# Sets attention: the weighed tails are added by VectorE on the values' bank, in place of a unit matrix on TensorE and a copy on ScalarE

## The chip, the cores and the metric

The kernel runs on one core of one Trainium2 chip. The metric is device time in microseconds for one execution, median of several runs. A core has TensorE (matrix products, its results land in banks of PSUM), VectorE, ScalarE and GpSimd (elementwise work) and queues that start DMAs. The engines run side by side, each in its own order, and meet only at semaphores.

## What is computed

A language model of two layers: token mixing, neighbourhood attention, a dense network, an attention over sets of tokens, a routed network of experts. Only the attention over sets matters here, with 16 sequences of 512 tokens, width 192 and 12 heads of 16:

```python
v = einsum('bhti,bhtj,eij->bhte', k, v0, Wv3) + bv
k_cum, v_cum = cumsum(k, axis=2), cumsum(v, axis=2)
K, V = slices of k_cum, v_cum over sets of 16, 32, ... 512 tokens
K_tail, V_tail = what the token's own block of 16 has summed up to it
att = softmax(concat([q . K (masked), q . K_tail]))
out = att[..., :-1] @ V + att[..., -1:] * V_tail
return out.transpose(...).reshape(B, T, C) @ Wproj.T
```

The change concerns the sum in the line that begins with `out`: the values of the sets, weighed, plus the tail, weighed.

## The kernel before

The stages follow each other. The one at hand is `sets_stage` (L1821). It handles one sequence at a time in a software pipeline over `STEPS`, s from -1 to 16 (the loop at L2122 on TensorE, and one like it on each engine). In step s TensorE prepares and projects the rows of sequence s+1 (`turn_rows`, `project`), builds the values and scores of sequence s (`repeat_keys`, `weigh`, `score`), and finishes sequence s-1 (`turn_probs`, `turn_sets`, `tails`, `values`, `project_out`). Fourteen steps, s from 1 to 14, hold all three kinds of work; step 15 prepares no sequence, step 16 only finishes one.

Three PSUM banks, `ring`, take the results of most of these steps in turn. `ring_table` writes down by hand in which order, and which engine empties each. A bank is claimed by TensorE (`claim`) once the use three places earlier has been emptied; the emptying engine counts up `act_out` (ScalarE) or `dve_out` (VectorE). So every engine's order is fixed, and an instruction that waits holds up all that is queued behind it on its engine.

The part that the change touches, for a sequence s-1, comes in two halves (`part` 0 and 1), both in step s:

- TensorE, `tails` (L2099): the weight of the tail of each head, spread over the head's rows.
- VectorE, `weigh_tails` (L2346): this bank times the running sums `v_sums`, written to `tail` in SBUF.
- TensorE, `values` (L2108, then L2110): four products of the sets' values with the probabilities into one bank, then a wait for `tail`, then a product of the unit matrix `idn` with `tail`, which adds it to the same bank.
- ScalarE, `copy_out` (the copy itself is at L2191, in `empty`): the bank to `out_t` in SBUF.
- TensorE, `project_out` (L2119): 16 products of `out_t` with the output weights into two banks; VectorE's `add` (L2361) puts them on the residual `H`.

Around them, in the order of each queue at the end of step s:

- TensorE: `values` 0, `tails` 1, `repeat_keys(s,5)`, `weigh(s,4)`, `score(s,3)`, `weigh(s,5)`, `repeat_keys(s+1,0)`, `values` 1, `project_out`; then step s+1: `turn_rows`, `turn_probs` 0, `repeat_keys(s+1,1)`, `weigh(s+1,0)`, a projection, `score(s+1,0)`, `turn_probs` 1 (L2080), whose second half claims the bank of the first scores.
- VectorE: `maxima(s,2)`, `denominators(s,1)` (L2342), `multiply(s,5)` (L2309), `weigh_tails` 1, `maxima(s,3)` (L2332, L2336), `denominators(s,2)`, `multiply_tails(s+1)` (L2323); then step s+1: `multiply(s+1,0)`, two `add` (L2361), `denominators(s,3)`, `sum_values(s)` (a scan at L2350, then `set_columns` from L1780 on), `multiply(s+1,1)`, `maxima(s+1,0)`.
- ScalarE: a projection's copy, `copy_out` 0, `scale_rows`, `exponentials(s,2)`, `copy_values` 1, `copy_out` 1, `exponentials(s,3)` (L2229); then step s+1.
- GpSimd scales the probabilities (`even`, L1989) as soon as each `denominators` is done.

Of the kernel before, what the change touches and what calls it, by code (L numbers as in the profile page):

```python
# [30 lines left out]
PAD = 32  # L31
# [1756 lines left out]
def ring_table():  # L1788

    order = []  # L1790
    for s in STEPS:
        x, v, o = 0 <= s + 1 < NB, 0 <= s < NB, 0 <= s - 1 < NB
        order += [("act", "x", s + 1, c) for c in range(2) if x]
        order += [("act", "probs", s - 1, 0, c) for c in range(2) if o]
        order += [("act", "proj", s + 1, V_A)] if x else []
        order += [("dve", "logits", s, 0, c) for c in range(2) if v]
        order += [("act", "probs", s - 1, 1, c) for c in range(2) if o]
        order += [("act", "proj", s + 1, K_A)] if x else []
        order += [("act", "probs", s - 1, 2, c) for c in range(2) if o]
        order += [("dve", "logits", s, 1, c) for c in range(2) if v]  # L1800
        order += [("act", "proj", s + 1, K_B)] if x else []
        order += [("act", "probs", s - 1, 3, c) for c in range(2) if o]
        order += [("act", "v_set", s - 1)] if o else []
        order += [("act", "proj", s + 1, Q_V_B)] if x else []
        order += [("dve", "tails", s - 1, 0)] if o else []
        order += [("dve", "logits", s, 2, c) for c in range(2) if v]
        order += [("act", "proj", s + 1, Q_A)] if x else []
        order += [("act", "values", s - 1, 0), ("dve", "tails", s - 1, 1)] if o else []
        order += [("dve", "logits", s, 3, c) for c in range(2) if v]
        order += [("act", "values", s - 1, 1)] if o else []  # L1810
        order += [("dve", "out", s - 1, c) for c in range(2) if o]
    emptied = {"act": 0, "dve": 0}
    numbers, owners = {}, []
    for number, use in enumerate(order):
        emptied[use[0]] += 1
        numbers[use[1:]] = number
        owners.append((use[0], emptied[use[0]]))
    return numbers, owners


def sets_stage(nc, H, idn, wqkv_t, wproj_t, wv_t, bv, const):  # L1821
# [10 lines left out]
    with ExitStack() as stage:  # L1832
# [62 lines left out]
        def is_out(*use):  # L1895

            return owners[number_of[use]][1]
# [45 lines left out]
        with nc.Block() as block:  # L1943
# [72 lines left out]
            def _(pe):  # L2016
# [85 lines left out]
                def values(s, part):  # L2102

                    pe.wait_ge(act_out, is_out("v_set", s))
                    to = claim("values", s, part)
                    for i in range(4):
                        pair = i if part == 0 else B_HEADS[i] // 2
                        pe.matmul(to[PAD * i:PAD * i + PAD, :], v_pair[:, part, PAD * i:PAD * i + PAD], probs_t[:, pair, :], start=True, stop=False)  # L2108
                    pe.wait_ge(dve_out, is_out("tails", s, part))
                    pe.matmul(to, idn[:, :], tail[:, part, :], start=False, stop=True).then_inc(filled, 1)  # L2110

                def project_out(s):
                    pe.wait_ge(act_out, is_out("values", s, 1))
                    for c in range(2):
                        to = claim("out", s, c)
                        for k in range(2):
                            tokens = slice(P * (2 * c + k), P * (2 * c + k) + P)
                            for part in range(2):
                                last = pe.matmul(to[:, D * k:D * k + D], out_t[:, part, tokens], wproj[:, part, :], start=(part == 0), stop=(part == 1))  # L2119
                        last.then_inc(filled, 1)  # L2120
# [58 lines left out]
            def _(act):  # L2179
# [9 lines left out]
                def empty(dst, src, *use):  # L2189
                    act.wait_ge(filled, is_filled(*use))  # L2190
                    act.activation(dst, src, ACT.Copy).then_inc(act_out, 1)  # L2191
# [43 lines left out]
                    act.wait_ge(v_scanned, s)  # L2235
                    act.activation(vT[:, part, :], v_ps[:, :], ACT.Identity, bias=bias[:, part:part + 1]).then_inc(v_out, 1)

                def copy_out(s, part):
                    empty(out_t[:, part, :], bank("values", s, part), "values", s, part)

                scale_rows(0)
                for s in STEPS:
                    x, v, o = has(s + 1), has(s), has(s - 1)
# [23 lines left out]
                        copy_values(s, 0)  # L2267
                    if x:
                        copy_projection(s + 1, Q_A)
                    if o:  # L2270
                        copy_out(s - 1, 0)
                    if has(s + 2):
                        scale_rows(s + 2)
                    if v:
                        exponentials(s, 2)
                        copy_values(s, 1)
                    if o:
                        copy_out(s - 1, 1)
                    if v:
                        exponentials(s, 3)  # L2280

# [1 line left out]
            def _(dve):  # L2283
# [60 lines left out]
                def weigh_tails(s, part):  # L2344
                    dve.wait_ge(filled, is_filled("tails", s, part))
                    dve.tensor_tensor(tail[:, part, :], bank("tails", s, part), v_sums[:, part, :], ALU.mult).then_inc(dve_out, 1)  # L2346

                def sum_values(s):
                    dve.wait_ge(v_out, 2 * s + 2)
                    dve.tensor_tensor_scan(v_sums[:, :, :].rearrange("p a t -> p (a t)"), going_on[:, :],  # L2350
# [13 lines left out]
                for s in STEPS:  # L2364
# [24 lines left out]
                    if v:  # L2389
                        maxima(s, 2)  # L2390
                        denominators(s, 1)
                        multiply(s, 5)
                    if o:
                        weigh_tails(s - 1, 1)
                    if v:
                        maxima(s, 3)
                        denominators(s, 2)
                    if x:
                        multiply_tails(s + 1)
# [638 lines left out]
```

## Time and profile before

| | us |
|---|---|
| median of 3 runs | 5131.32 (5129.75 to 5137.12) |
| the profiled execution | 5133.64 |
| its span, first to last instruction | 5131.7 |
| TensorE busy, whole span | 4128.1 (80%) |
| VectorE busy | 2810.5 (55%) |
| ScalarE busy | 2149.3 (42%) |
| GpSimd busy | 1234.8 (24%) |

The sets stage takes from about 3150 to 3905 us of the span. Busy shares over the whole span mix stages with different limits, so the stage has to be read by itself: the timeline of its engines over one step, in which each row gives the start, the duration, the engine, the line, what is written from what, how often, and in brackets how long the engine had been idle and for whom it waited. Where the count is over one, the duration is that of the whole group. Every matrix product in 32-bit floats stands as two matrix instructions in the trace. A step's order of work repeats itself, so one step can stand for the fourteen full ones.

### The profile page before, as it was taken

To read this page: it belongs to the slowest core of one execution; us is meant where nothing else is said; L and a number is where in the kernel's file an instruction comes from. 1 tells how busy PE (TensorE), PEld (TensorE's weight loads), DVE (VectorE), ACT (ScalarE), POOL (GpSimd) and SP (SyncE) were. 2 spreads that over 40 slices of the span, in tenths; PEclk is the share of its full clock that TensorE was granted. 3 is DMA by queue.
4 is the path that set the end of the run, shared out by engine and by line. 5 is a ranking of instruction groups with operands and counts; after the bars stand their busy time and mean duration, and the time that the engine had idled before them with its cause. 6 is when DMAs were issued, how large, how long until landed. Compare 5 with 4: busy or idle time off the path is not lost. (4 is left out here: it accounts for less than half of the span.)

```text
span 5131.7 us, 72239 instructions
## 1 busy us (share of the span) xinstructions
PE 4128.1 (80%) x20332; PEld 2059.9 (40%) x20332; DVE 2810.5 (55%) x4864; ACT 2149.3 (42%) x4488; POOL 1234.8 (24%) x1426
## 2 busy tenths in 40 slices
PE   4669999886699998848888797999994406999992
PEld 3323333333233333422666464444442104677662
DVE  3978888649788886451444232777777501111113
ACT  2536666535366665322666122656652101111110
POOL 5730000007300000020222000222212274444430
PEclk8879999998799999955999898999996658999996
DMA  6632222106322221000111102544440003433345
GB/s 82 181 115 79 79 74 80 37 1 184 112 81 77 77 80 34 0 7 2 25 25 25 34 0 46 91 84 79 79 84 28 27 0 82 107 102 100 105 103 161
DMA packets 412754, 354.95 MB, mean 69 GB/s; under 512 B 68157, under 2 KB 370192, under 8 KB 412624
## 3 DMA queue, kind: packets, MB, share of 16 engines
q1 hardware_dynamic: 381648, 309.24, 23.4%
q0 software_dynamic: 22528, 37.85, 3.6%
q10 hardware_dynamic: 8448, 6.29, 0.4%
q8 instruction: 62, 1.02, 0.1%
q14 instruction: 68, 0.56, 0.0%
HBM read 246.46 MB, written 105.55 MB: 69 GB/s over the span
## 5 line engine op out<-in xcount | busy, mean ns | idle before, releaser
L796 DVE TENSOR_REDUCE att_neg_max<-att_s_ps 128x1 f32<-128x512 f32 x1536 | 995.2, 685 | 195.7 <-PE att_s_ps L610 188.7
L738 ACT ACTIVATE att_probs<-att_st_ps 128x1024 f32<-128x1024 f32 x768 | 750.2, 1016 | 404.3 <-PE att_st_ps L673 404.3
L610 PE MATMUL att_s_ps<-main_H 96*128 96x512 bf16 x1536 | 556.1, 395 | 97.4 <-DVE att_neg_max L796 62.4
L673 PE MATMUL att_st_ps<-main_H 99*128 99x512 bf16 x1536 | 460.5, 382 | 13.2 <-DMA main_H<-att_max_rows 6.5
L2566 PE MATMUL slots_hid_ps<-slots_xT,slots_w 96*128 96x512 f32 x960 | 420.3, 594 | 0.0
L654 PE MATMUL att_o_ps<-att_probs,att_v_sb 128*32 128x512 f32 x3072 | 409.5, 605 | 1.4 <-ACT att_probs L738 1.4
L2603 ACT ACTIVATE slots_hid<-slots_hid_ps 128x512 f32<-128x512 f32 x240 | 143.3, 597 | 617.1 <-PE slots_hid_ps L2566 617.1
L610 PEld LDWEIGHTS att_s_ps<-main_H 96*128 96x128 bf16 x1536 | 132.9, 97 | 609.6 <-DVE att_neg_max L796 510.1
L2577 PE MATMUL slots_out_ps<-slots_w,slots_hid 128*128 128x192 f32 x1920 | 318.7, 326 | 1.3 <-DVE slots_y L2627 1.3
L2577 PEld LDWEIGHTS slots_out_ps<-slots_w,slots_hid 128*128 128x128 f32 x1920 | 311.1, 190 | 2.0 <-issue 2.0
L771 POOL CAST att_max_parts<-att_neg_max 128x16 bf16<-128x16 f32 x96 | 18.9, 196 | 1214.6 <-DVE att_neg_max L796 1214.6
L2619 DVE TENSOR_SCALAR slots_xT<-slots_turned_ps,experts_gamma_beta 96x512 f32<-96x512 f32 x80 | 61.0, 802 | 416.1 <-PE slots_turned_ps L2554 416.1
L2309 DVE TENSOR_TENSOR sets_outer<-sets_rep_ps,sets_v_rep 128x2048 f32<-128x2048 f32 x96 | 218.7, 2278 | 88.9 <-PE sets_rep_ps L2048 78.5
L2566 PEld LDWEIGHTS slots_hid_ps<-slots_xT,slots_w 96*128 96x128 f32 x960 | 182.0, 191 | 212.3 <-issue 212.3
L913 PE MATMUL dense_out_ps<-dense_staged,tok_wf 128*128 128x512 f32 x576 | 250.6, 598 | 16.0 <-ACT dense_staged L900 16.0
L2229 ACT ACTIVATE sets_probs<-sets_logits,sets_less_high 128x17 f32<-128x17 f32 (+3 forms) x768 | 239.4, 319 | 0.0
L473 PE MATMUL proj_v_ps<-tok_wv,proj_staged 128*128 128x384 f32 x256 | 128.9, 664 | 115.4 <-DVE proj_v_sb L507 115.4
L2523 POOL DMA_INDIRECT y_rows<-slots_y,slots_index_out x160 | 156.4, 978 | 206.7 <-DVE slots_y L2627 170.2
L1989 POOL TENSOR_TENSOR sets_probs<-sets_probs,sets_recip 128x204 f32<-128x204 f32 (+1 forms) x64 | 106.1, 1657 | 381.7 <-DVE sets_recip L2342 381.7
L673 PEld LDWEIGHTS att_st_ps<-main_H 99*128 99x128 bf16 x1536 | 137.2, 98 | 120.8 <-ACT att_probs L738 33.0
L2627 DVE COPY slots_y<-slots_out_ps 128x384 f32<-128x384 f32 x80 | 40.9, 552 | 261.7 <-PE slots_out_ps L2577 261.7
L913 PEld LDWEIGHTS dense_out_ps<-dense_staged,tok_wf 128*128 128x128 f32 x576 | 110.5, 192 | 154.9 <-issue 154.9
(311 smaller groups left out, 7067.7 us busy)
## 6 DMA issues: line engine op xcount, KB each, us to landing
slots_w<-in_L_ffn_w_dram SPq DMA_DIRECT2D x80, 576.0 KB, 5.1
main_H<-q_parts SPq DMA_DIRECT2D x576, 64.0 KB, 2.2
main_H<-k_parts SPq DMA_DIRECT2D x576, 64.0 KB, 2.2
sets_v_rep<-v_rows SPq DMA_DIRECT2D x256, 128.0 KB, 4.8
v_rows<-proj_v_sb SPq DMA_DIRECT2D x96, 256.0 KB, 3.1
att_v_sb<-v_rows SPq DMA_DIRECT2D x96, 256.0 KB, 2.9
q_parts<-main_H SPq DMA_DIRECT2D x96, 192.0 KB, 2.3
k_parts<-main_H SPq DMA_DIRECT2D x96, 192.0 KB, 2.6
```

The source lines that it names most:

```text
L610: pe.matmul(s_ps[:, m % 2, :], q_sb[0:96, s, h, P * q:P * q + P], k_sb[0:96, s, h, :], start=True, stop=True).then_inc(s_done, 1)
L654: last = pe.matmul(o_ps[PAD * h:PAD * h + PAD, :], v_sb[:, s, t, PAD * h:PAD * h + PAD], probs[:, t % 2, h, :], start=(t == 0), stop=(t == ...
L673: last = pe.matmul(st_ps[:, h, :], k_sb[0:ROWS, s, h, P * t:P * t + P], q_sb[0:ROWS, s, h, :], start=True, stop=True)
L738: act.activation(probs[:, t % 2, 2 * half:2 * half + 2, :], st_ps[:, 2 * half:2 * half + 2, :], ACT.Exp, scale=SCALE).then_inc(exp_done, 1)
L796: dve.tensor_reduce(neg_max[:, s % 2, h, q:q + 1], s_ps[:, m % 2, :], AX.X, ALU.max, negate=True).then_inc(s_read, 1)
L913: last = pe.matmul(out_ps[:, half, m, :], wf[:, g, P * m:P * m + P], staged[:, half, g, :], start=(g == 0), stop=(g == NG - 1))
L2229: last = act.activation(probs[:, q, h, 0:w], logits[:, q % 2, h, 0:w], ACT.Exp, bias=less_high[:, q % 2, h:h + 1], accum_out=density[:, q, ...
L2309: dve.tensor_tensor(outer[:, r % 2, :, :], rep_ps[:, :, :], v_rep[:, r // 2, :, :], ALU.mult).then_inc(outer_done, 1)
L2523: pool.indirect_dma_start(y_rows[:, :], bass.IndirectOffsetOnAxis(ap=index_out[:, c, k:k + 1].bitcast(U32), axis=0), y[:, c, k, :], None). ...
L2566: last = pe.matmul(hid_ps[:, at, :], w1_sb[:, c, k, P * m:P * m + P], xT[:, c, k, :], start=(k == 0), stop=(k == 1))
L2577: last = pe.matmul(out_ps[:, k // 2, D * (k % 2):D * (k % 2) + D], hid[:, c, m, P * k:P * k + P], w2_sb[:, c, m, :], start=(m == 0), stop= ...
L2603: act.activation(hid[:, c, m, :], hid_ps[:, (c * M + m) % 4, :], ACT.Silu).then_inc(func_done, 1)
```

## The change

VectorE gets a new operation, `add_tails`: it waits for the values' bank and for `tail`, adds the two and writes `out_t`. TensorE no longer multiplies the unit matrix with `tail` (L2110), ScalarE no longer copies the bank (`copy_out`), `project_out` waits for VectorE in place of ScalarE, and `ring_table` names VectorE as the one that empties the two values' banks. The order on VectorE: `add_tails` of half 0 comes between `denominators(s,1)` and `multiply(s,5)`, that of half 1 between `maxima(s,3)` and `denominators(s,2)`. From the second sequence on, `add_tails` also waits until the sequence before it has been projected, since both write `out_t`.

```diff
--- before.py
+++ after.py
@@ -1805,9 +1805,9 @@
         order += [("dve", "tails", s - 1, 0)] if o else []
         order += [("dve", "logits", s, 2, c) for c in range(2) if v]
         order += [("act", "proj", s + 1, Q_A)] if x else []
-        order += [("act", "values", s - 1, 0), ("dve", "tails", s - 1, 1)] if o else []
+        order += [("dve", "values", s - 1, 0), ("dve", "tails", s - 1, 1)] if o else []
         order += [("dve", "logits", s, 3, c) for c in range(2) if v]
-        order += [("act", "values", s - 1, 1)] if o else []
+        order += [("dve", "values", s - 1, 1)] if o else []
         order += [("dve", "out", s - 1, c) for c in range(2) if o]
     emptied = {"act": 0, "dve": 0}
     numbers, owners = {}, []
@@ -2105,12 +2105,11 @@
                     to = claim("values", s, part)
                     for i in range(4):
                         pair = i if part == 0 else B_HEADS[i] // 2
-                        pe.matmul(to[PAD * i:PAD * i + PAD, :], v_pair[:, part, PAD * i:PAD * i + PAD], probs_t[:, pair, :], start=True, stop=False)
-                    pe.wait_ge(dve_out, is_out("tails", s, part))
-                    pe.matmul(to, idn[:, :], tail[:, part, :], start=False, stop=True).then_inc(filled, 1)
+                        last = pe.matmul(to[PAD * i:PAD * i + PAD, :], v_pair[:, part, PAD * i:PAD * i + PAD], probs_t[:, pair, :], start=True, stop=True)
+                    last.then_inc(filled, 1)
 
                 def project_out(s):
-                    pe.wait_ge(act_out, is_out("values", s, 1))
+                    pe.wait_ge(dve_out, is_out("values", s, 1))
                     for c in range(2):
                         to = claim("out", s, c)
                         for k in range(2):
@@ -2235,9 +2234,6 @@
                     act.wait_ge(v_scanned, s)
                     act.activation(vT[:, part, :], v_ps[:, :], ACT.Identity, bias=bias[:, part:part + 1]).then_inc(v_out, 1)
 
-                def copy_out(s, part):
-                    empty(out_t[:, part, :], bank("values", s, part), "values", s, part)
-
                 scale_rows(0)
                 for s in STEPS:
                     x, v, o = has(s + 1), has(s), has(s - 1)
@@ -2267,15 +2263,11 @@
                         copy_values(s, 0)
                     if x:
                         copy_projection(s + 1, Q_A)
-                    if o:
-                        copy_out(s - 1, 0)
                     if has(s + 2):
                         scale_rows(s + 2)
                     if v:
                         exponentials(s, 2)
                         copy_values(s, 1)
-                    if o:
-                        copy_out(s - 1, 1)
                     if v:
                         exponentials(s, 3)
 
@@ -2344,6 +2336,13 @@
                 def weigh_tails(s, part):
                     dve.wait_ge(filled, is_filled("tails", s, part))
                     dve.tensor_tensor(tail[:, part, :], bank("tails", s, part), v_sums[:, part, :], ALU.mult).then_inc(dve_out, 1)
+
+                def add_tails(s, part):
+                    dve.wait_ge(filled, is_filled("values", s, part))
+                    dve.wait_ge(dve_out, is_out("tails", s, part))
+                    if s:
+                        dve.wait_ge(filled, is_filled("out", s - 1, 1))
+                    dve.tensor_tensor(out_t[:, part, :], bank("values", s, part), tail[:, part, :], ALU.add).then_inc(dve_out, 1)
 
                 def sum_values(s):
                     dve.wait_ge(v_out, 2 * s + 2)
@@ -2389,11 +2388,17 @@
                     if v:
                         maxima(s, 2)
                         denominators(s, 1)
+                    if o:
+                        add_tails(s - 1, 0)
+                    if v:
                         multiply(s, 5)
                     if o:
                         weigh_tails(s - 1, 1)
                     if v:
                         maxima(s, 3)
+                    if o:
+                        add_tails(s - 1, 1)
+                    if v:
                         denominators(s, 2)
                     if x:
                         multiply_tails(s + 1)
```

## Rows read from the trace of the kernel before

**Rows 1.** The page: busy us, share and instructions of each engine.
```profile
PE 4128.1 (80%) x20332; PEld 2059.9 (40%) x20332; DVE 2810.5 (55%) x4864; ACT 2149.3 (42%) x4488; POOL 1234.8 (24%) x1426
```

**Rows 2.** Two stretches: length, busy PE PEld DVE ACT POOL, clock, DMA, GB/s.
```profile
3536.00:3578.00 42.00, 39.51 (x231) 17.24 (x229) 31.37 (x51) 24.84 (x111) 9.50 (x8) 1.00 0.45 79
3578.00:3620.00 42.00, 40.16 (x226) 18.96 (x230) 28.91 (x49) 25.62 (x119) 7.52 (x7) 0.96 0.44 74
```

**Rows 3.** Timeline, VectorE, the next two steps: start, us, engine, line, operation.
```profile
3582.11 2.23 DVE L2350 TENSOR_TENSOR_SCAN sets_v_sums<-sets_going_on,sets_vT 128x1024 f32<-128x1024 f32 x1
...
3627.53 2.23 DVE L2350 TENSOR_TENSOR_SCAN sets_v_sums<-sets_going_on,sets_vT 128x1024 f32<-128x1024 f32 x1
```

**Rows 4.** Timeline, TensorE, one step; in brackets idle before, and releaser.
```profile
3523.28 1.12 PE L2110 MATMUL sets_ring<-sets_tail,main_idn 128*128 128x512 f32 x2
...
3525.33 1.14 PE L2048 MATMUL sets_rep_ps<-sets_qkv,sets_repeat 32*128 32x512 f32 x8
...
3531.37 1.06 PE L2108 MATMUL sets_ring<-sets_probs_t,sets_v_pair 128*32 128x512 f32 x8
3532.36 1.12 PE L2110 MATMUL sets_ring<-sets_tail,main_idn 128*128 128x512 f32 x2
3534.18 2.87 PE L2119 MATMUL sets_ring<-sets_wproj,sets_out_t 128*128 128x192 f32 x16 [0.69 <-ACT sets_out_t L2191]
...
3545.66 0.55 PE L2080 MATMUL sets_ring<-main_idn,sets_probs 128*128 128x128 f32 x3 [1.13 <-DVE sets_logits L2332]
```

**Rows 5.** Timeline, ScalarE, the end of the same step.
```profile
3533.53 0.60 ACT L2191 ACTIVATE sets_out_t<-sets_ring 128x512 f32<-128x512 f32 x1 [2.35 <-PE sets_ring L2110]
3534.02 0.34 ACT L2229 ACTIVATE sets_probs<-sets_logits,sets_less_high 128x64 f32<-128x64 f32 x1
...
3537.66 0.34 ACT L2229 ACTIVATE sets_probs<-sets_logits,sets_less_high 128x64 f32<-128x64 f32 x1
```

**Rows 6.** Timeline, VectorE, the same step.
```profile
3526.62 2.29 DVE L2309 TENSOR_TENSOR sets_outer<-sets_rep_ps,sets_v_rep 128x2048 f32<-128x2048 f32 x1 [4.74 <-PE sets_rep_ps L2048]
3528.83 0.68 DVE L2346 TENSOR_TENSOR sets_tail<-sets_ring,sets_v_sums 128x512 f32<-128x512 f32 x1
...
3530.47 0.95 DVE L2336 TENSOR_REDUCE sets_less_high<-sets_logits 128x12 f32<-128x768 f32 x1
3531.34 0.22 DVE L2342 RECIPROCAL sets_recip<-sets_density 128x12 f32<-128x12 f32 x1
3531.48 1.16 DVE L2323 TENSOR_TENSOR sets_q_tail<-sets_qkv,sets_k_sums 128x1024 f32<-128x1024 f32 x1
3532.55 2.28 DVE L2309 TENSOR_TENSOR sets_outer<-sets_rep_ps,sets_v_rep 128x2048 f32<-128x2048 f32 x1
3535.78 0.56 DVE L2361 TENSOR_TENSOR main_H<-sets_ring,main_H 128x384 f32<-128x384 f32 x1 [0.95 <-PE sets_ring L2119]
3537.08 0.56 DVE L2361 TENSOR_TENSOR main_H<-sets_ring,main_H 128x384 f32<-128x384 f32 x1 [0.74 <-PE sets_ring L2119]
3538.13 0.23 DVE L2342 RECIPROCAL sets_recip<-sets_density 128x12 f32<-128x12 f32 x1 [0.49 <-ACT sets_probs L2229]
3538.27 2.23 DVE L2350 TENSOR_TENSOR_SCAN sets_v_sums<-sets_going_on,sets_vT 128x1024 f32<-128x1024 f32 x1
```

**Rows 7.** Groups by line, 3284 to 3788 us: count, busy, mean ns, idle.
```profile
L2110 PE MATMUL sets_ring<-sets_tail,main_idn 128*128 128x512 f32 x44 | 24.8, 645 | 0.0
...
L1780 DVE COPY sets_v<-sets_v_sums 128x64 f32<-128x64 f32 x11 | 14.3, 1300 | 0.4
...
L1780 DVE COPY sets_k<-sets_k_sums 128x64 f32<-128x64 f32 x12 | 2.6, 216 | 0.4
```

**Rows 8.** Half a us at 3279.5 and at 3723, columns as in rows 2.
```profile
3279.50:3280.00 0.50, 0.50 (x8) 0.20 (x8) 0.47 (x5) 0.00 (x0) 0.00 (x0) 0.50 1.08 275
...
3723.00:3723.50 0.50, 0.50 (x6) 0.18 (x6) 0.50 (x3) 0.07 (x1) 0.00 (x0) 0.50 0.00 0
```

**Rows 9.** Timeline, TensorE, the stage's last step.
```profile
3899.66 2.87 PE L2119 MATMUL sets_ring<-sets_wproj,sets_out_t 128*128 128x192 f32 x16 [0.69 <-ACT sets_out_t L2191]
```

## The prediction

> **What bounds the kernel now.** I read the page first: TensorE is the busiest engine, 80% of the span [rows 1], but that is a mean over stages. So I cut the stage of the sets into stretches of about a step. TensorE works 39.5 of 42 us there, VectorE 31.4, ScalarE 24.8 [rows 2]. TensorE nearly bounds the stage, and its few idle places tell what a saving on it is worth. Next the length of a step: the scan of the values starts at 3538.27 and again at 3582.11, so a step takes 43.84 us [rows 3, 6]. The following one takes 45.42 (to 3627.53), and in the stretch that holds its start the granted clock is 0.96, not 1.00 [rows 2, 3]: for part of it TensorE had run at 0.50, which is 1.2 GHz in place of 2.4. I call that a fall. Cutting the stage into stretches of 2 us and less shows five in the fourteen full steps, the first around 3280 and the last around 3723 [rows 8], and one costs 45.42 - 43.84 = 1.58 us. Last the timeline of each engine at the end of a step, where the edit lies. The reader is to see two things. On TensorE the second unit product, then 0.69 us idle for ScalarE's copy, then the output projection; and, 11 us on, 1.13 us idle for VectorE's scores, ahead of the second half of the probabilities' turn [rows 4]. On ScalarE the copy of half 1 at 3533.53 had stood waiting 2.35 us, with the twelve exponentials of the last scores behind it, which run from 3534.02 to 3538.0 [rows 5]; the reciprocal on VectorE waits for them and the scan is behind it [rows 6]. So the circle that sets the step runs: TensorE to the end of the values' half 1, unit product, copy, exponentials, reciprocal, scan, sets' columns, multiply, scores, TensorE again.
>
> **The change, part by part.** The unit products: two per step of 1.12 us, 32 in all in 16 steps [rows 4, 7]; neighbours overlap a little, so I count 1.06 each, as long as the product beside it. The first stands in the unbroken run of TensorE: everything behind it starts 1.06 us earlier, 14 times. This holds if VectorE keeps pace: its multiply waits 4.74 us for TensorE, then runs from 3526.62 on [rows 6]; it moves along with the product that it waits for. Its result was there at 3528.83, about half a us before TensorE needed it, and both shift alike.
>
> The new addition of half 0 reads a bank of 128x512 and one operand in SBUF, like the tails' product: 0.68 us, 0.60 to the next start [rows 6]. The values it needs end where the first unit product now begins, 3523.28 [rows 4], within the 4.74 us in which VectorE does nothing. Cost: nothing. Were this cover gone, it would be 0.6 us a step. On ScalarE the copy of half 0 goes, which is off the circle.
>
> The addition of half 1 is the one that costs. It waits for the values' half 1, and behind it on VectorE are queued the reciprocal, the tails' product of keys, the multiply of the next step, two additions to the residual, the reciprocal of the last scores and the scan. Before, these ran ahead of the project-out, in TensorE's shadow. Now: the values' half 1 ends at 3531.37 + 1.06 - 1.06 = 3531.37. From there: 0.15 to the start on VectorE (the product at 3525.33 + 1.14 released the multiply at 3526.62); 0.60 addition; 0.14 reciprocal; 1.07 keys' tails (3531.48 to 3532.55); 2.21 multiply (3526.62 to 3528.83); two residual additions of 0.56, 0.50 each start to start; 0.14 reciprocal [rows 4, 6]. Sum 5.31 us, and the scan starts. Before, from the end of the values' half 1 (3532.43) to the scan at 3538.27 it was 5.84. The exponentials no longer matter: with nothing to wait for in front of them they begin at the maximum's end, 3530.47 + 0.95 - 1.06, plus handing over, about 3530.5, and end about 3534.5, two us before the reciprocal asks. From the scan on (7.39 us to TensorE's 3545.66) all is as before.
>
> So a full step gets shorter by 1.06 + (5.84 - 5.31) = 1.59 us, not by the 2.12 of the two products and not by the exponentials' wait: the second unit product, the copy and the wait on ScalarE are traded for a chain on VectorE that is late next. A check on TensorE's side: project-out would start about 3532.3 instead of 3534.18, but the next step's second turned bank waits for the first residual addition (about 3536.1) and the probabilities for the second (3536.7); from there TensorE has 6.4 us of work to the place where it waits for the scores, which come at about 3544.1. It still waits, about 0.9 us. VectorE's chain decides.
>
> Fourteen full steps: 14 x 1.59 = 22.3 us. The last two steps have no next sequence to multiply or none at all; there the output projection again waits 0.69 us for the copy [rows 9], and a unit product is replaced by nothing and a copy by an addition of the same length: about 2.1 each, 4.2 together. Sum without the clock: 26.5 us.
>
> Then the falls. They come right after the stretch with the small score products, the turned probabilities and the 1.13 us idle; that stretch keeps its form. Which of the steps fall isn't set by a step's work alone, since equal steps differ. The bounds are 0 and 14 of 14, from 5 fewer to 9 more, -7.9 to +14.2 us. I take three more (8 of 14), +4.7: dense products leave, idle stays (I count 2.6 us a step in place of 2.4), so the share of work in a step sinks from 94% to 92%. The Trainium skill, "TensorE: Matmul & The Clock Gate", section "What's actually happening", says that the low clock is the default and activity lifts it; section "Part 4: PE-mode transpose" says that transposes don't count as activity in the same way. By that rule the project-out, parted from the values by a wait, and the turns behind it could fall too; it is the second rival.
>
> 26.5 - 4.7 = 21.8. Against the profiled execution's 5133.64 this gives 5111.8; the median of the runs shown is 2.3 lower and gives 5109.5. I say 5110.
>
> **Rivals.** First, the full saving: VectorE's chain is cheaper than I count, or falls get rarer. TensorE alone: 16 x 2.12 = 33.9 us, 5131.3 - 33.9 = 5097. For it speaks that TensorE is 94% busy; against it the two residual additions, whose banks TensorE needs. Chance 0.09.
>
> Second, the clock, and it ends slower. Each full step falls after its scores (14.2 us more than now), and a second time at the turned rows and probabilities, where TensorE would now idle twice. If this second one is covered by the 0.9 us idle, it costs 1.58 - 0.9 = 0.7 each, 10 us: 26.5 - 14.2 - 10 = 2 us gain, 5129. If it isn't covered, 14 x 1.58 = 22.1: 26.5 - 14.2 - 22.1 = -10, 5141. It turns to a loss from 17 more falls on. Against it: the same turns stand in every step today, and none of the five falls begins behind them. Chance 0.06 for about the same, 0.04 for slower.
>
> Third, the addition, or what it pushes, meets GpSimd. The copy of the value columns takes 1.30 us, that of the keys, of the same shape, 0.22 [rows 7]: here VectorE can lose 1.08 us beside GpSimd's scaling. If each step lost that much on the new chain, the gain is 26.5 - 14 x 1.08 = 11.4 and with my falls 6.7: 5125, the same. Against it: the reciprocal starts GpSimd's scaling, and the same two instructions follow it as before; the addition itself runs ahead of it. The Trainium skill, "SBUF — State Buffer", section "SBUF: two separate sides", says that VectorE and GpSimd lock each other out when VectorE's operation has two SBUF inputs or takes both ports. The addition has one input in PSUM, so by that rule it costs 0. Chance 0.06. That the sum comes out in some other way, with no effect, I give 0.02.
>
> **How the numbers follow.** Forecast (0.73): 5110, with its own range of 0 to 14 falls, 5131.3 - 26.5 - 7.9 = 5097 to 5131.3 - 26.5 + 14.2 = 5119. The range reaches up to 5122 for a chain up to 0.2 us longer per step, and down to 5096. What this measurement can tell from no change is about 0.2%, 10.3 us, so faster means below 5121. Faster: 0.73 + 0.09 + 0.03 of the third rival's milder form = 0.85. Same: 0.06 + 0.03 + 0.02 = 0.11. Slower: 0.04.
>
> **What would show it.** Right: the scan-to-scan distance is 42.25 us in a step with no fall; VectorE runs without idle from the addition of half 1 to the scores of the next step; the exponentials of the last scores start about 3 us before where they did, and their reciprocal no longer waits; TensorE waits for the residual additions at the second turned rows and the first probabilities. Wrong: a distance of 41.7 (the full saving), the addition of half 0 making the multiply late, an addition well over 0.7 us, GpSimd's scaling longer than now, or the clock under 1.00 in over 8 of 14 steps.

## The result, and the profile after

| | before | after |
|---|---|---|
| median | 5131.32 us | 5103.64 us (5100.71 to 5110.70, 5 runs) |
| ratio | | 0.9946, 95% interval 0.9935 to 0.9958 |
| the profiled execution | 5133.64 us | 5109.22 us |

The kernel is 27.7 us faster by the medians, 24.4 by the profiled executions. The forecast was 5110, the range 5096 to 5122. First the page, whole span:

```profile
span 5107.4 us, 72143 instructions
...
PE 4093.7 (80%) x20268; PEld 2049.9 (40%) x20268; DVE 2827.9 (55%) x4896; ACT 2135.7 (42%) x4456; POOL 1237.9 (24%) x1426
```

TensorE has 34.4 us less work, 32 pairs of instructions less, and VectorE 17.4 more [rows 1]. Which of it shows in the time is read from a step. Two neighbouring scans of the values on VectorE, timeline (start, us, engine, line, operation):

```profile
3571.45 2.22 DVE L2349 TENSOR_TENSOR_SCAN sets_v_sums<-sets_going_on,sets_vT 128x1024 f32<-128x1024 f32 x1
...
3613.40 2.23 DVE L2349 TENSOR_TENSOR_SCAN sets_v_sums<-sets_going_on,sets_vT 128x1024 f32<-128x1024 f32 x1
```

The distance of two scans is the length of a step: 3613.40 - 3571.45 = 41.95 us in a step without a fall of the clock, where it was 43.84 [rows 3, 6], so 1.89 us less. Now VectorE over the end of a step, in brackets idle before and releaser:

```profile
3514.95 0.69 DVE L2345 TENSOR_TENSOR sets_out_t<-sets_ring,sets_tail 128x512 f32<-128x512 f32 x1 [1.54 <-PE sets_ring L2108]
3516.95 2.29 DVE L2301 TENSOR_TENSOR sets_outer<-sets_rep_ps,sets_v_rep 128x2048 f32<-128x2048 f32 x1 [1.32 <-PE sets_rep_ps L2048]
...
3520.80 0.95 DVE L2328 TENSOR_REDUCE sets_less_high<-sets_logits 128x12 f32<-128x768 f32 x1
3522.83 0.69 DVE L2345 TENSOR_TENSOR sets_out_t<-sets_ring,sets_tail 128x512 f32<-128x512 f32 x1 [1.08 <-PE sets_ring L2108]
3523.44 0.22 DVE L2334 RECIPROCAL sets_recip<-sets_density 128x12 f32<-128x12 f32 x1
3523.58 1.16 DVE L2315 TENSOR_TENSOR sets_q_tail<-sets_qkv,sets_k_sums 128x1024 f32<-128x1024 f32 x1
3524.66 2.28 DVE L2301 TENSOR_TENSOR sets_outer<-sets_rep_ps,sets_v_rep 128x2048 f32<-128x2048 f32 x1
3526.85 1.01 DVE L2360 TENSOR_TENSOR main_H<-sets_ring,main_H 128x384 f32<-128x384 f32 x2
3527.78 0.22 DVE L2334 RECIPROCAL sets_recip<-sets_density 128x12 f32<-128x12 f32 x1
3527.91 2.23 DVE L2349 TENSOR_TENSOR_SCAN sets_v_sums<-sets_going_on,sets_vT 128x1024 f32<-128x1024 f32 x1
```

The addition of half 0 has 1.54 us idle ahead of it and 1.32 behind it: it fits into what was one wait of 4.74 [rows 6]. The addition of half 1 has waited 1.08 us for TensorE. From then on there is no bracket: reciprocal, keys' tails, multiply, two residual additions, reciprocal and scan follow each other, where in the kernel before waits of 0.95, 0.74 and 0.49 us stood between them [rows 6]. TensorE over the same time:

```profile
3513.81 1.07 PE L2108 MATMUL sets_ring<-sets_probs_t,sets_v_pair 128*32 128x512 f32 x8
3514.70 1.04 PE L2099 MATMUL sets_ring<-sets_probs_t,sets_tail_to 128*32 128x512 f32 x8
...
3521.70 1.07 PE L2108 MATMUL sets_ring<-sets_probs_t,sets_v_pair 128*32 128x512 f32 x8
3523.58 2.87 PE L2118 MATMUL sets_ring<-sets_wproj,sets_out_t 128*128 128x192 f32 x16 [0.81 <-DVE sets_out_t L2345]
3526.28 0.60 PE L2030 MATMUL sets_ring<-main_idn,sets_rows 128*96 128x128 f32 x4
3527.45 0.64 PE L2030 MATMUL sets_ring<-main_idn,sets_rows 128*96 128x128 f32 x4 [0.57 <-DVE main_H L2360]
...
3535.29 0.55 PE L2080 MATMUL sets_ring<-main_idn,sets_probs 128*128 128x128 f32 x3 [1.10 <-DVE sets_logits L2324]
```

After half 0's values the tails of half 1 start at once. The output projection waits 0.81 us for the addition (0.69 for ScalarE's copy before), and the second turned probabilities 1.10 for the scores (1.13 before) [rows 4]. The wait of 0.57 us of the second turned rows, for the first residual addition, is new. Last ScalarE, the values' copy and the first of the last exponentials:

```profile
3520.77 0.69 ACT L2235 ACTIVATE sets_vT<-sets_v_ps,sets_bias 128x512 f32<-128x512 f32 x1 [0.70 <-PE sets_v_ps L2059]
3521.79 0.35 ACT L2228 ACTIVATE sets_probs<-sets_logits,sets_less_high 128x64 f32<-128x64 f32 x1 [0.34 <-DVE sets_less_high L2328]
```

The exponentials start at 3521.79, 0.04 us after the maximum on VectorE ends (3520.80 + 0.95). They wait for nothing of the output any more. Before, they started 1.59 us after the end of the values' half 1 (3531.37 + 1.06) [rows 4, 5], now 0.98 ahead of it (3521.70 + 1.07).

### The profile page after: what moved, and what is told of

The parts are those of the page before. It is cut to its first block and busy times, and to the rows that moved or that the text cites. A ratio compares the mean times of both kernels' runs of the same rounds, so it can differ in the third digit from the quotient of the medians.

```text
span 5107.4 us, 72143 instructions
## 1 busy us (share of the span) xinstructions
PE 4093.7 (80%) x20268; PEld 2049.9 (40%) x20268; DVE 2827.9 (55%) x4896; ACT 2135.7 (42%) x4456; POOL 1237.9 (24%) x1426
## 5 line engine op out<-in xcount | busy, mean ns | idle before, releaser
L2632 DVE COPY slots_y<-slots_out_ps 128x384 f32<-128x384 f32 x80 | 40.9, 552 | 261.7 <-PE slots_out_ps L2582 261.7
```

## The experiments

The runs came in three groups of four, each group on one chip together with the kernel before. Times are to be compared within a group, since the kernel before itself took 5130.8, 5137.5 and 5129.4 us in the three. The distance of two scans in a step without a fall repeats to 0.02 us within a run, but for one or two steps in some kernels that are 0.35 us longer at the full clock; so the verdicts go by that distance. A fall is a step that is longer by about 1.6 us, with the clock at 0.50 for part of it; I count them over the thirteen full steps behind the first, whose first us is at the low clock, or turns to it, in every kernel. The first four runs and the doubled additions have one time each, the others two to four; two times of one kernel can differ by 10 us (5127.5 to 5137.1 for the kernel before), so the single times by themselves tell little.

| run | edit | expected step | step | falls | median, us | before in that group |
|---|---|---|---|---|---|---|
| kernel before | | | 43.84 | 5 | | |
| changed kernel | | 42.25 | 41.95 | 6 | 5103.64 | |
| half0_only | half 0 of the change | 42.68 | 42.64 | 3 | 5112.59 | 5130.83 |
| half1_only | half 1 of the change | 43.1 | 43.15 | 10 | 5134.41 | 5130.83 |
| vector_copies | move without the saving | 44.15 | 44.17 | 1 | 5136.87 | 5130.83 |
| no_unit_product | saving without the move | 41.6 | 41.62 | 6 | 5102.62 | 5130.83 |
| keys_first | VectorE's order | 41.3 | 41.18 | 2 | 5098.07 | 5137.48 |
| values_first | TensorE's order | 40.9 | 40.79 | 2 | 5089.15 | 5137.48 |
| add1_twice | addition 1 doubled | 42.55 | 42.55 | 5 | 5122.33 | 5137.48 |
| add0_twice | addition 0 doubled | 41.95 | 41.95 | 6 | 5117.25 | 5137.48 |
| values_first_scale_late | both orders | 39.7 | 39.73 | 0 | 5063.93 | 5129.36 |
| change_scale_late | GpSimd's scaling later | 40.9 | 40.90 | 0 | 5082.53 | 5129.36 |
| before_scale_late | the same in the kernel before | 42.7 | 42.49 | 0 | 5107.61 | 5129.36 |
| change_again | none | 41.95 | 41.95 | 7 | 5105.70 | 5129.36 |

**Each half alone.** Half 0 by VectorE, half 1 as before:

```diff
-        order += [("dve", "values", s - 1, 1)] if o else []
+        order += [("act", "values", s - 1, 1)] if o else []
...
+                    if part == 1:
+                        pe.wait_ge(dve_out, is_out("tails", s, part))
+                        last = pe.matmul(to, idn[:, :], tail[:, part, :], start=False, stop=True)
...
                         copy_values(s, 1)
+                    if o:
+                        copy_out(s - 1, 1)
...
-                    if o:
-                        add_tails(s - 1, 1)
```

> Only half 0 of the change: VectorE adds the tail of half 0, half 1 keeps the unit product on TensorE and ScalarE's copy. The measure is the distance from one values' scan to the next in a step without a fall of the clock: 43.84 us in the kernel before, 41.95 in the changed one. My theory (first unit product leaves an unbroken run of TensorE, its addition is covered by VectorE's idle time): 43.84 - 1.16 = 42.68 us, and ScalarE still waits about 2.3 us ahead of its copy of half 1. Rival A (the gain comes from ScalarE's exponentials, which no longer stand behind the copy of half 1): 43.84, no gain here. Rival B (VectorE's additional work is paid for in full): 43.84 - 1.16 + 0.6 = 43.3.

VectorE's timeline, two scans:

```profile
3487.82 2.23 DVE L2358 TENSOR_TENSOR_SCAN sets_v_sums<-sets_going_on,sets_vT 128x1024 f32<-128x1024 f32 x1
...
3530.47 2.23 DVE L2358 TENSOR_TENSOR_SCAN sets_v_sums<-sets_going_on,sets_vT 128x1024 f32<-128x1024 f32 x1
```

42.65 us here, 42.64 in most steps: 1.20 us less than before. The unit product of half 0 is worth what TensorE's run gets shorter by, and VectorE's addition costs nothing. Rivals A and B fall. Then the same diff with the halves exchanged:

> Only half 1 of the change: VectorE adds the tail of half 1, half 0 keeps the unit product and ScalarE's copy. My theory (the circle over ScalarE's copy and exponentials, 5.84 us from the values' end to the scan, is replaced by a chain of 5.14 us on VectorE): 43.84 - 0.7 = 43.1 us per step without a fall. Rival A (the exponentials' wait is the gain): 43.84 - 1.9 = 42.0. Rival C (TensorE's own time counts, the unit product's 1.06 us): 42.8.

The scan's distances here are 43.14 to 43.15 us in three steps, 44.73 to 44.79 in nine, and 46.51 in one; two scans with a fall between them:

```profile
3493.57 2.23 DVE L2358 TENSOR_TENSOR_SCAN sets_v_sums<-sets_going_on,sets_vT 128x1024 f32<-128x1024 f32 x1
...
3538.30 2.23 DVE L2358 TENSOR_TENSOR_SCAN sets_v_sums<-sets_going_on,sets_vT 128x1024 f32<-128x1024 f32 x1
```

Half 1 alone is worth 0.69 us a step, as the theory has it; the whole of the exponentials' wait (rival A) it is not. Yet its one run took 5134.4 us, no less than the one of the kernel before in that group. Ten of the thirteen steps fall. The gain of 14 x 0.69 = 9.7 us is gone by five more falls than before (8.0 us) and one of them longer by another 1.8: from the first scan to the last this kernel takes 660.2 us, the kernel before 661.1. One of these falls in TensorE's timeline, and the granted clock there (the last three numbers are clock, DMA share, GB/s):

```profile
3633.58 0.55 PE L2080 MATMUL sets_ring<-main_idn,sets_probs 128*128 128x128 f32 x3 [1.10 <-DVE sets_logits L2333]
3634.05 2.03 PE L2048 MATMUL sets_rep_ps<-sets_qkv,sets_repeat 32*128 32x512 f32 x8
3636.01 1.82 PE L2059 MATMUL sets_v_ps<-sets_outer,sets_wv 128*32 128x512 f32 x8
```

```profile
3634.00:3636.00 2.00, 2.00 (x10) 0.46 (x8) 1.82 (x11) 0.49 (x1) 0.00 (x0) 0.54 0.29 82
3636.00:3638.00 2.00, 2.00 (x13) 0.45 (x10) 1.74 (x1) 0.00 (x0) 1.21 (x2) 0.61 0.67 144
```

The repeated keys take 2.03 us and the weighing 1.82, at a granted clock of 0.54 and 0.61 over the two stretches, where 1.14 and 1.06 is usual.

**Move and saving apart.** The unit products stay and VectorE copies:

```diff
-                        last = pe.matmul(..., start=True, stop=True)
-                    last.then_inc(filled, 1)
+                        pe.matmul(..., start=True, stop=False)
+                    pe.wait_ge(dve_out, is_out("tails", s, part))
+                    pe.matmul(to, idn[:, :], tail[:, part, :], start=False, stop=True).then_inc(filled, 1)
...
-                    dve.tensor_tensor(out_t[:, part, :], bank("values", s, part), tail[:, part, :], ALU.add).then_inc(dve_out, 1)
+                    dve.tensor_copy(out_t[:, part, :], bank("values", s, part)).then_inc(dve_out, 1)
```

> The move without the saving: both unit products stay on TensorE, and VectorE copies the two banks (a plain copy in place of the addition) in ScalarE's stead. My theory: the chain on VectorE starts after the unit product, 1.06 later than in the changed kernel, and runs from there as now; together with the unit product of half 0 the step is 41.95 + 1.16 + 1.06, about 44.15 us, 0.3 longer than before although ScalarE's exponentials start early. Rival A (exponentials are the gain): about 42 us. Rival C (TensorE's time decides): 43.84, as before.

```profile
3494.47 2.22 DVE L2350 TENSOR_TENSOR_SCAN sets_v_sums<-sets_going_on,sets_vT 128x1024 f32<-128x1024 f32 x1
...
3533.56 0.69 DVE L2346 COPY sets_out_t<-sets_ring 128x512 f32<-128x512 f32 x1 [2.10 <-PE sets_ring L2110]
...
3538.64 2.22 DVE L2350 TENSOR_TENSOR_SCAN sets_v_sums<-sets_going_on,sets_vT 128x1024 f32<-128x1024 f32 x1
```

44.17 us a step, 0.33 longer than before, though ScalarE's exponentials are free here too. VectorE waits 2.10 us for the second unit product, and the chain behind it is late. Freed exponentials bring nothing by themselves: rival A is out. The copy takes 0.69 us, as long as the addition; so the sum rides on it at no cost. Conversely, the kernel before with the unit products taken out (the weighed tails are left out of the sum):

```diff
                     for i in range(4):
-                        pe.matmul(..., start=True, stop=False)
-                    pe.wait_ge(dve_out, is_out("tails", s, part))
-                    pe.matmul(to, idn[:, :], tail[:, part, :], start=False, stop=True).then_inc(filled, 1)
+                        last = pe.matmul(..., start=True, stop=True)
+                    last.then_inc(filled, 1)
```

> The saving without the move: the kernel before without the two unit products, ScalarE copies as before; the weighed tails are computed but not added, so that part of the sum is left out. My theory: the circle over ScalarE stays as it was and gets shorter by both products, 43.84 - 2.2 = 41.6 us, 0.3 less than the changed kernel: that is what the chain on VectorE costs. Rival C (TensorE's time decides, VectorE's chain costs nothing): 41.95 as in the changed kernel. Rival A (without the move the exponentials still stand behind the copy, so little is gained): 42.7 or more.

```profile
3479.35 2.23 DVE L2349 TENSOR_TENSOR_SCAN sets_v_sums<-sets_going_on,sets_vT 128x1024 f32<-128x1024 f32 x1
...
3520.97 2.23 DVE L2349 TENSOR_TENSOR_SCAN sets_v_sums<-sets_going_on,sets_vT 128x1024 f32<-128x1024 f32 x1
```

3520.97 - 3479.35 = 41.62. The saving alone is 2.22 us a step, the move alone costs 0.33, and 43.84 - 2.22 + 0.33 = 41.95 is what the change measures. The two effects add up.

**What VectorE's additions cost.** In the changed kernel one addition is done twice, into a tile of its own first (the lines that declare the tile and its semaphore are left out):

```diff
...
+                    if part == 1:
+                        dve.wait_ge(spared, s)
+                        dve.tensor_tensor(spare[:, :], bank("values", s, part), tail[:, part, :], ALU.add).then_inc(spared, 1)
                     dve.tensor_tensor(out_t[:, part, :], bank("values", s, part), tail[:, part, :], ALU.add).then_inc(dve_out, 1)
```

> The changed kernel, with the addition of half 1 done twice, the first time into a spare tile. My theory: it stands on the chain that sets the step, so a step without a fall takes 41.95 + 0.6 = 42.55 us. Rival C (TensorE's time decides, VectorE is 55% busy): 41.95, as TensorE's work is unchanged.

```profile
3528.35 0.69 DVE L2349 TENSOR_TENSOR sets_spare<-sets_ring,sets_tail 128x512 f32<-128x512 f32 x1 [1.08 <-PE sets_ring L2110]
3528.95 0.68 DVE L2350 TENSOR_TENSOR sets_out_t<-sets_ring,sets_tail 128x512 f32<-128x512 f32 x1
```

```profile
3491.47 2.23 DVE L2354 TENSOR_TENSOR_SCAN sets_v_sums<-sets_going_on,sets_vT 128x1024 f32<-128x1024 f32 x1
...
3534.02 2.23 DVE L2354 TENSOR_TENSOR_SCAN sets_v_sums<-sets_going_on,sets_vT 128x1024 f32<-128x1024 f32 x1
```

The second addition starts 0.60 after the first, and the step takes 42.55: 0.60 more. On VectorE, 55% busy, this place is paid for in full. The same with `part == 0`:

> The changed kernel, with the addition of half 0 done twice, the first time into a spare tile. My theory: VectorE is idle for 1.5 us before and 1.3 us behind it, so this costs nothing: 41.95 us per step without a fall. Rival B (each operation of VectorE is paid for): 42.55.

```profile
3405.58 2.22 DVE L2354 TENSOR_TENSOR_SCAN sets_v_sums<-sets_going_on,sets_vT 128x1024 f32<-128x1024 f32 x1
...
3447.53 2.23 DVE L2354 TENSOR_TENSOR_SCAN sets_v_sums<-sets_going_on,sets_vT 128x1024 f32<-128x1024 f32 x1
```

41.95 us, as expected: the other place is free.

**The order around the addition of half 1.** VectorE's reciprocal and keys' tails ahead of it:

```diff
                     if v:
                         maxima(s, 3)
+                        denominators(s, 2)
+                    if x:
+                        multiply_tails(s + 1)
                     if o:
                         add_tails(s - 1, 1)
-                    if v:
-                        denominators(s, 2)
-                    if x:
-                        multiply_tails(s + 1)
```

> The changed kernel, with the reciprocal and the keys' tails product of VectorE moved ahead of the addition of half 1, into the 1.08 us in which VectorE waits for the values. My theory (VectorE's chain from the addition to the scan is what a step waits for): the chain gets 1.2 us shorter, but the second residual addition then waits for the end of the output projection, so of this 0.65 to 0.7 arrive: 41.95 - 0.7 = about 41.3 us per step without a fall, some 9 us for the kernel against the changed one at equal falls of the clock. Rival C (TensorE's time decides): 41.95. Rival D (nothing of the order matters, as the same work is done): 41.95.

```profile
3479.55 2.23 DVE L2349 TENSOR_TENSOR_SCAN sets_v_sums<-sets_going_on,sets_vT 128x1024 f32<-128x1024 f32 x1
...
3520.73 2.23 DVE L2349 TENSOR_TENSOR_SCAN sets_v_sums<-sets_going_on,sets_vT 128x1024 f32<-128x1024 f32 x1
```

41.18, 0.77 less. The work is the same, only put into VectorE's wait; rivals C and D fall. The ratio to the kernel before is 0.9924 (0.9908 to 0.9941). TensorE's order instead:

```diff
-                    if x:
-                        repeat_keys(s + 1, 0)
                     if o:
                         values(s - 1, 1)
+                    if x:
+                        repeat_keys(s + 1, 0)
+                    if o:
                         project_out(s - 1)
```

> The changed kernel, with TensorE's values of half 1 put ahead of the first repeated keys of the next sequence. My theory: the addition starts 1.07 us earlier and runs while TensorE repeats keys, so the output projection no longer waits and VectorE's idle time ahead of the addition is gone: 41.95 - 1.07 = 40.9 us per step without a fall, some 15 us for the kernel at equal falls. Rival C (TensorE's time decides; its work is the same, and only the wait of 0.81 us goes): 41.1 at best, 41.95 if that wait turns up elsewhere. More or fewer falls of the clock move the total by 1.6 us each.

TensorE's timeline:

```profile
3514.32 1.04 PE L2108 MATMUL sets_ring<-sets_probs_t,sets_v_pair 128*32 128x512 f32 x8
3515.29 1.14 PE L2048 MATMUL sets_rep_ps<-sets_qkv,sets_repeat 32*128 32x512 f32 x8
3516.36 2.87 PE L2118 MATMUL sets_ring<-sets_wproj,sets_out_t 128*128 128x192 f32 x16
...
3527.93 0.55 PE L2080 MATMUL sets_ring<-main_idn,sets_probs 128*128 128x128 f32 x3 [1.10 <-DVE sets_logits L2325]
```

The repeated keys stand between the values and the projection, so the addition runs beside them and the projection's bracket is gone. 40.79 us a step, 1.16 less; ratio 0.9904 (0.9888 to 0.9921). The wait of 1.10 us for the scores is still there.

**GpSimd's scaling, and the falls.** The third rival had named a copy on VectorE that takes 1.30 us for the values and 0.22 for the keys [rows 7]. It is on the chain in both kernels. GpSimd's scaling is released by the reciprocal right ahead of the scan, so I put the reciprocal behind. The run values_first_scale_late has TensorE's order of values_first besides, before_scale_late is the kernel before with this edit, and change_again is the changed kernel itself:

```diff
-                    if o:
+                    if o and not v:
                         denominators(s - 1, 3)
+                    if o:
                         sum_values(s - 1)
+                    if o and v:
+                        denominators(s - 1, 3)
```

> Values of half 1 ahead of the repeated keys, as in values_first (40.79 us per step without a fall, 3 falls in its fourteen full steps), and the reciprocal of the last scores moved behind the sum of the values on VectorE (but for the last step), so that GpSimd's scaling no longer meets the copy of the value columns. That copy takes 1.30 us beside the scaling, that of the keys' columns 0.22 alone. My theory: VectorE's chain gets 1.08 us shorter, 39.7 us per step, and TensorE's idle time ahead of the second turned probabilities falls from 1.10 to about 0. Rival C (TensorE bounds the step already): 40.8. On the falls, theory F: they begin with that idle time, so there are none now in the full steps after the first. Rival G: the small score products and the turns are enough by themselves, so some 3 to 6 falls stay.

> The changed kernel with the reciprocal of the last scores moved behind the sum of the values alone. My theory: 41.95 - 1.08 = about 40.9 us per step, with TensorE's idle time ahead of the second turned probabilities near 0. Theory F: no falls in the full steps after the first, where the changed kernel had 6. Rival G: 4 to 7 falls.

> The kernel before with the reciprocal of the last scores moved behind the sum of the values, nothing else. The wait for ScalarE's exponentials moves with it. My theory: 43.84 - 1.08, and 0.3 to 0.5 less still, as the scan no longer waits for the exponentials: TensorE's wait of 1.13 us ahead of the second turned probabilities is all that can go, so about 42.7 us per step. Theory F: no falls after the first steps. Rival G: 3 to 5 falls.

> The changed kernel once more, on the same chip as the three above, for the comparison: 0.9946 of the kernel before, 41.95 us per step without a fall, 5 to 8 falls.

Groups by line in values_first_scale_late, 3284 to 3788 us (count, busy us, mean ns, idle before and its releasers):

```profile
L2080 PE MATMUL sets_ring<-main_idn,sets_probs 128*128 128x128 f32 x300 | 44.8, 278 | 1.3 <-DVE main_H L2361 0.5 <-DVE sets_logits L2325 0.4
...
L1780 DVE COPY sets_k<-sets_k_sums 128x64 f32<-128x64 f32 x13 | 2.8, 216 | 0.4
L1780 DVE COPY sets_v<-sets_v_sums 128x64 f32<-128x64 f32 x12 | 2.6, 214 | 0.4
```

The scan twice, and GpSimd's scaling of the last scores:

```profile
3507.16 2.28 DVE L2350 TENSOR_TENSOR_SCAN sets_v_sums<-sets_going_on,sets_vT 128x1024 f32<-128x1024 f32 x1
...
3546.89 2.28 DVE L2350 TENSOR_TENSOR_SCAN sets_v_sums<-sets_going_on,sets_vT 128x1024 f32<-128x1024 f32 x1
```

```profile
3511.27 1.47 POOL L1989 TENSOR_TENSOR sets_probs<-sets_probs,sets_recip 128x768 f32<-128x768 f32 x1 [6.17 <-DVE sets_recip L2335]
```

In the kernel before, the same scaling ran beside the scan and the copy, and took 3.33 us:

```profile
3538.44 3.33 POOL L1989 TENSOR_TENSOR sets_probs<-sets_probs,sets_recip 128x768 f32<-128x768 f32 x1 [4.81 <-DVE sets_recip L2342]
```

So both engines lose time when they meet. The values' copy now takes 0.214 us, like the keys'. The turned probabilities wait 1.3 us in all over some twelve steps, 0.4 of it for the scores, where 1.10 had been the wait in each step. The step is 39.73 us in this kernel, 40.90 in the changed one with this edit (1.05 less) and 42.49 in the kernel before (1.35 less, more than the 1.1 expected; TensorE's idle time in such a step fell by 1.12, from 2.51 to 1.38, and where the rest comes from is open). Their ratios to the kernel before are 0.987 (0.9853 to 0.9886), 0.9908 (0.9888 to 0.9928) and 0.9957 (0.9941 to 0.9972). The first beats both kernels: 5063.93 against 5105.70 us of the changed kernel in the same group.

In all three there is no fall in these thirteen steps, against 5, 6 and 7 with the wait in place. In the eleven profiles that have the wait there are 53 falls in these steps, and each begins between 0.5 us ahead of the end of this wait and 1.3 behind it. That is what theory F says. The edit also moves GpSimd's scaling, but the scaling alone doesn't keep the falls away: step 15, which prepares no sequence, has the wait in all three kernels still, 2.6 to 2.7 us long, and in each of them the clock falls within 1.0 us behind its end. (That step has less work for TensorE too, so it is support, not proof.) And a wait of 1.1 us doesn't decide alone, since half1_only and vector_copies have the same 1.10 us and count 10 falls and 1. The falls don't scatter, though: in the profile of the kernel before, from 3323.4 us on, every third step falls, in that of the changed kernel, from 3365.5 on, every second. That points at the timing of the steps rather than at their work; no run tests it.

## Why the prediction was right

**The circle.** That a step is set by a circle from TensorE over VectorE's scan and scores, and that VectorE's chain is late next, was right. Doubling the two additions, each half alone, and move and saving apart all measured within 0.05 us of what this circle gives, once its terms have the sizes that the changed kernel's trace shows (1.16 for the first unit product, 5.14 for the chain). TensorE's waits came where they were forecast: projection 0.81 (0.93 by the forecast's times), second turned rows 0.57, scores 1.10 (0.9). The wait forecast ahead of the first probabilities did not show. One reading was loose: the forecast says that in the kernel before the operations now behind the addition ran ahead of the output projection. The two residual additions, the last reciprocal and the scan started behind its start there (3534.18) as well [rows 4, 6]; the sum of 5.84 against 5.31 doesn't depend on it.

**The size of the step's gain was off.** Forecast 1.59, measured 1.89. Two terms were too small. The first unit product I counted at 1.06; half0_only gives 1.20. The tails that follow the values start 0.89 us after them (3513.81 to 3514.70), while the unit product had started 0.99 after its values [rows 4], so the seam gets shorter too. The chain I summed to 5.31; it measured 3527.91 - 3522.77 = 5.14. The hand-over from TensorE took 0.06 and not 0.15, and the two residual additions 0.93 together, not 1.00. Fourteen steps of 0.30 are 4.2 us.

**The last two steps** I put at 4.2 us together. The distance to the last scan fell from 38.32 to 36.12, and that from the last scan to the last residual addition from 15.93 to 12.68: 5.4 us. Part of this is the clock and not the work: in the kernel before it falls once more behind the last scan, from 3890 us on, in the changed one it doesn't. So the 1.2 us above the forecast may be no more than that fall.

**The falls** were forecast at three more than before; there were one and two more in the two profiles of this kernel. The direction was right, but with counts from 1 to 10 in kernels of the same wait that is luck, and the reason I gave for it is not shown: vector_copies keeps both unit products on TensorE and fell once, no_unit_product lacks them and fell six times. Nor was its size: TensorE's share of work in a step went from 94.3 to 93.2%, not to 92, which doesn't follow from the forecast's own 2.6 us idle of 42.25 either. The bounds, 0 and 14, carried the forecast. The second rival was that the turned rows fall on their own. The Trainium skill, "TensorE: Matmul & The Clock Gate", section "Part 4: PE-mode transpose", says that transposes don't count as activity in the same way as other products. The trace doesn't show such a fall here: none began behind the turned rows, with 0.57 us idle between them, in either profile.

These terms take 4.2, 1.2 and 1.6 to 3.2 us off the forecast, which was 6.4 us above the measured median: they err to the same side. The start of the stage gave part back in the profiled execution: its first scan came at 3229.77, not 3225.52. The work ahead of the stage is the same, and in change_again that scan came at 3225.79: scatter between executions.

**The rivals.** The full saving, 2.12 a step, did not come; keys_first and values_first show what was left of it. GpSimd did not meet the addition: it took 0.69 us at the most, and the copy stayed at 1.30. But the rival's row held 1.08 us per step that were to be had, in both kernels, and I used it only as a danger. The Trainium skill, "SBUF — State Buffer", section "Who interferes with whom", says that a VectorE instruction in a mode that takes both ports and one of GpSimd hold the shared pair of ports in turns, the later one blocked for the whole instruction. The trace agrees: the copy takes 1.30 us beside the scaling, 0.21 without.

## What to carry to other kernels

When work moves off the busiest engine, sum the chain that takes over from the point of the hand-over to the place where the busy engine waits again; saving and move can then be priced apart, and they add up. An operation on an engine that is 55% busy is free in one place and paid in full in another, 8 us on. Where an engine waits, look for queued work that can be done meanwhile, and look for two engines that hold each other up: values_first and the later scaling together, with no work removed, brought 41.8 us against the changed kernel, more than the change itself. Of this, 14 x 2.22 = 31 us are shorter steps; the rest is about what the seven falls cost that no longer came.

## What the runs showed of the hardware beyond that

Variants of one stage, with the same work but for 1 or 2 us a step, had from 0 to 10 falls of TensorE's clock from 2.4 to 1.2 GHz in thirteen steps, at about 1.6 us each. All began at the same place of the step, at the end of a wait of about 1.1 us that follows small score products and turned probabilities; with that wait near 0 there were none, and with it the count followed no work that I can name. It turned a gain of 9.7 us into none (half1_only). So a variant that is better by its step can measure as no better. I did not try to hold the count fixed while changing the wait's length in small steps; what decides between 1 and 10 falls at the same wait stays open.
